# Score operands as two float32r parts in four 32-row strips, with row scores issued ahead of the scores

## The chip, the cores and the metric

One core of one Trainium2 chip runs the kernel. The metric is the device time of one execution in microseconds. Matmuls run on TensorE (PE, its weight loads PEld), reductions on VectorE (DVE), exponentials on ScalarE (ACT), splits and other element-wise work on GpSimd (POOL); SyncE (SP) issues nearly all DMAs.

## The reference

A gated cross-attention block followed by a gated feed-forward block, for 16 batches of 256 tokens, width 128, 16 heads of depth 8, and 1601 context rows per batch:

```
q = layernorm(x) @ wq.T + bq ; k = ctx @ wk.T + bk ; v = ctx @ wv.T + bv
attn = softmax(q k.T / sqrt(8))          # for each of 16 heads: 256 x 1601
x = x + tanh(g_xattn) * ((attn v) @ wd.T + bd)
s = sigmoid(layernorm(x) @ gate_W) * route ; top 2 of 8 experts, weights s / sum
x = x + tanh(g_ffn) * (sum_e gate_e * (gelu(xn W1_e + b1_e) W2_e + b2_e) + gelu(xn Ws1 + bs1) Ws2 + bs2)
```

All of it is float32, and the softmax needs q.k far more precisely than one bfloat16 product gives it. The scores are computed twice: once to find each row's maximum, once for the exponentials.

## The kernel before

The work goes in 32 steps, two for each batch; a step has 8 of the 16 heads, as four pairs of heads in two sides (side 0 and 1 are the first and second pairs of slots). Each step has these kinds of units, and one letter for each in a written order:

- **S**, row scores (`row_scores`, L1026): queries are the weights, 512 keys move; both sides go at once into one of two two-bank slots of PSUM (`b_ps`). DVE takes the maximum of a slot (`maximum`, L1244). 24 such units and 2 for the last 65 keys of all pairs (L1247) make a step. The maxima of the whole step are negated, split into three bfloat16 parts, turned on PE (**T**, L915), copied by ACT (L807), and moved by six DMAs (`move_maxima`, L451) into three rows of the query operand, against three rows of ones in the key operand.
- **P**, scores of one pair of units (`score_pair`, L1044): 128 keys are the weights, 256 queries move; four matmuls, two sides by two halves `a`, into two of the three banks of `a_ps`. The row maximum is subtracted by the three extra rows. ACT takes the exponential of each bank (L773) into `probs`. A pair waits until the first exponential of the pair before has left its bank:

```python
if at + 1 >= AB:
    pe.wait_ge(a_taken, at + 2 - AB)
```

- **V**, half of a value tile (`values`, L1062): four float32 matmuls into four 32-column groups of `o_ps`; two V in a row become one tile of full width.
- small letters: projections of keys and values (k L905, v L909), the dense layer (d L932), and the chunk's FFN (f, y, c) and query work (q).

The scores are float32 products made of bfloat16 ones. Keys and queries are each split into three bfloat16 parts (`split3` on POOL, L666 to L672), and six products of parts are kept. With 8 rows of depth for each product that is 48 rows, 51 with the maxima, in a side of 64 rows. The parts go through DRAM (L580, L582, L432) and come back in the operand's order of rows (`load_keys` L513, `load_queries` L442), some steps ahead.

The order of units on PE, ACT and DVE is the string `PLAN`, one line for each of four phases of a chunk; no scheduler changes it. The row scores of a step run beside the scores of the step before, 10 units ahead (`S_AHEAD`). Before step 0 there is a stretch with row scores alone, and in the last step no row scores are left. SP's queue runs in program order: in each step it moves outputs, stores key parts, loads operands of a later step and moves the maxima.

Of the kernel before, what the change touches and what calls it, by code (L numbers as in the profile page):

```python
# [36 lines left out]
KPART = [0, 1, 2, 0, 0, 1]  # L37
QPART = [0, 0, 0, 1, 2, 1]
SIDE = 64
ROWS = DH * len(KPART)  # L40
MROWS = ROWS + 3
KEPT = 4
PLACES = [(0, 4), (4, 6)]
Q_STORED = [(0, 3), (3, 5), (5, 6)]
# [8 lines left out]
SUNITS = FULL + QTILES  # L53
S_AHEAD = 10
# [13 lines left out]
OP_DMAS = 2 * (len(PLACES) + 1)  # L68
OUT_DMAS = 3
MAX_DMAS = 6  # L70
PART_STORES = 4
# [10 lines left out]
BF16 = mybir.dt.bfloat16  # L82

# [196 lines left out]
def score_run(n):  # L280

    s, i = n // SUNITS, n % SUNITS
    if i >= FULL:
        return s, i - FULL, None, None
    if s == 0:
        return s, i % QTILES, i // QTILES % GP, FIRST_RUNS[i // (GP * QTILES)]
    return s, i // RUNS % QTILES, i // (QTILES * RUNS), i % RUNS


def flamingo_block(nc, x, ctx_t, wq, wk, wv, wd, bq, bk, bv, bd, g_attn, g_ffn,  # L290
                   gate_w, w1, ws1, w2, ws2, b1, bs1, b2s, route, ident_in, earlier_in, pick_in, out):
    with ExitStack() as ctx:
# [6 lines left out]

        q_dram = nc.dram_tensor("q_dram", [CHUNKS, len(QPART), 64, 2, CHUNK], BF16, kind="Internal").ap()  # L300
        k_dram = nc.dram_tensor("k_dram", [2, KEPT, 64, 2, CTX], BF16, kind="Internal").ap()
# [12 lines left out]
        one, minus_half = sb("one", [128, 1]), sb("minus_half", [128, 4])  # L314
# [19 lines left out]
        q_parts = sb("q_parts", [128, 3, CHUNK], BF16)  # L334
# [3 lines left out]
        k_parts = sb("k_parts", [128, 3, CTX], BF16)  # L338
        k_row = sb("k_row", [3, CTX], BF16)
        k_op = [sb(f"k_op{i}", [128, GP, CTX], BF16) for i in range(4)]  # L340
        q_op = [sb(f"q_op{i}", [128, GP, SEQ], BF16) for i in range(4)]
# [4 lines left out]
        nm_parts = sb("nm_parts", [128, QTILES, 2, 3, GP], BF16)  # L346
        nm_t, ident_b = sb("nm_t", [6 * GP, SEQ], BF16), sb("ident_b", [128, 128], BF16)
# [8 lines left out]
        g_all = sb("g_all", [128, GELU_TILES, CHUNK])  # L356
        hid = sb("hid", [128, GELU_TILES, CHUNK])
# [53 lines left out]
        def operands_in(engine, s):  # L411

            if s == 0:
                engine.wait_ge(q0_in, 32)
                for arrived in k0_in:
                    engine.wait_ge(arrived, 16 * 2 * len(PLACES))
            else:
                engine.wait_ge(op_in[s % 4], 16 * OP_DMAS * (s // 4 + (s % 4 > 0)))

# [14 lines left out]
        def load_queries(engine, s, arrived):  # L434

            b, g = s // 2, s % 2
            queries_stored(engine, b // 2)
            qd = q_dram[b // 2, :, :, :, SEQ * (b % 2):SEQ * (b % 2) + SEQ].rearrange("n (d p) a q -> (n d) p a q",
                                                                                   p=PAIRS)
            for side in range(2):  # L440
                pairs = slice(GP * g + 2 * side, GP * g + 2 * side + 2)
                engine.dma_start(q_op[s % 4][SIDE * side:SIDE * side + ROWS, :, :],  # L442
                                 qd[:, pairs].rearrange("r p a q -> r (p a) q")).then_inc(arrived, 16)

        def move_maxima(engine, s, sides=range(2)):

            engine.wait_ge(a_taken, a_done("T", s))
            for side in sides:
                for n in range(3):
                    row, col = SIDE * side + ROWS + n, 3 * GP * side + GP * n  # L450
                    engine.dma_start(q_op[s % 4][row:row + 1, :, :], nm_t[col:col + GP, :]).then_inc(m_in[s % 2], 16)  # L451

        def set_ones(engine, buffers):

            engine.wait_ge(row_set, 1)
            for i in buffers:
                for side in range(2):
                    engine.dma_start(k_op[i][SIDE * side + ROWS:SIDE * side + MROWS, :, :],
                                     k_row[:, :].unsqueeze(1).broadcast_to([3, GP, CTX])).then_inc(k_ones[i], 16)

        def split_first_run(engine, chain, i, done, copy):
# [3 lines left out]
            whole, parts = k_t[:, k0:k0 + n_keys], [k_parts[:, part, k0:k0 + n_keys] for part in range(3)]  # L465
            copy(parts[0], whole).then_inc(chain, 1)
            engine.wait_ge(chain, done + 1)
            engine.tensor_tensor(whole, whole, parts[0], ALU.subtract).then_inc(chain, 1)
            engine.wait_ge(chain, done + 2)
            copy(parts[1], whole).then_inc(chain, 1)  # L470
            engine.wait_ge(chain, done + 3)
            engine.tensor_tensor(parts[2], whole, parts[1], ALU.subtract).then_inc(chain, 1)
# [5 lines left out]
        def _(sp):  # L478
# [26 lines left out]
            def load_keys(s, cols, arrived):  # L505
# [3 lines left out]
                for side in range(2):  # L509
                    pairs = slice(GP * g + 2 * side, GP * g + 2 * side + 2)  # L510
                    for r0, r1 in PLACES:
                        to = slice(SIDE * side + DH * r0, SIDE * side + DH * r1)
                        sp.dma_start(k_op[s % 4][to, :, cols], kd[0:DH * (r1 - r0), pairs, :, cols]  # L513
                                     .rearrange("r p a c -> r (p a) c")).then_inc(arrived, 16)
# [61 lines left out]
            def store_parts(b, cols, written):  # L576

                for a in range(2):
                    rows = slice(64 * a, 64 * a + 64)
                    sp.dma_start(k_dram[b % 2, 0:3, :, a, cols].rearrange("n r c -> r n c"),  # L580
                                 k_parts[rows, :, cols]).then_inc(written, 16)
                    sp.dma_start(k_dram[b % 2, 3, :, a, cols], k_parts[rows, 0, cols]).then_inc(written, 16)  # L582
# [35 lines left out]
            for s in range(FIRST, LAST + 1):  # L618
# [3 lines left out]
                if s == -1:  # L622
                    move_maxima(sp, 0, [0])
# [29 lines left out]
        def _(pool):  # L653
            pool.memset(one[:, :], 1.0).then_inc(ones_set, 1)
            pool.memset(minus_half[:, :], -0.5).then_inc(ones_set, 1)

            def ones(like, rows_of=slice(0, 128)):

                factor = one[rows_of, :]
                while len(factor.shape) < len(like.shape):  # L660
                    factor = factor.unsqueeze(1)
                return factor.broadcast_to(list(like.shape))

            def split3(chain, done, whole, parts):

                pool.tensor_tensor(parts[0], whole, ones(whole, slice(0, whole.shape[0])), ALU.mult).then_inc(chain, 1)  # L666
                pool.wait_ge(chain, done + 1)
                pool.tensor_tensor(whole, whole, parts[0], ALU.subtract).then_inc(chain, 1)  # L668
                pool.wait_ge(chain, done + 2)
                pool.tensor_tensor(parts[1], whole, ones(whole, slice(0, whole.shape[0])), ALU.mult).then_inc(chain, 1)  # L670
                pool.wait_ge(chain, done + 3)
                pool.tensor_tensor(parts[2], whole, parts[1], ALU.subtract).then_inc(chain, 1)  # L672
# [41 lines left out]
            def split_keys(b, i):  # L714
# [5 lines left out]
                split3(k_chain, 4 * (len(KRUN) * (b - 1) + i), k_t[:, cols], [k_parts[:, n, cols] for n in range(3)])  # L720

            def split_queries(c):
# [4 lines left out]
                split3(q_chain, 4 * c, q_t[:, :], [q_parts[:, i, :] for i in range(3)])  # L727

            pool.wait_ge(ones_set, 2)
# [5 lines left out]
            for i in (2, 3):  # L735
                split_first_run(pool, k_second, i, 4 * (i - 2),
                                lambda part, whole: pool.tensor_tensor(part, whole, ones(whole), ALU.mult))
# [28 lines left out]
        def _(act):  # L766
# [74 lines left out]
            for s in range(FIRST, LAST + 1):  # L841
                if s == 0:
                    act.wait_ge(const_in, 16 * len(consts))
                for kind, unit in ORDER[s]:
# [3 lines left out]
                    elif kind == "A":  # L848
                        aux_unit(*unit)
                        if unit == ("T", 0, 0):  # L850
                            move_maxima(act, 0, [1])
# [7 lines left out]
        def _(pe):  # L859
# [8 lines left out]
            def a_unit(kind, n, i):  # L868
# [42 lines left out]
                else:  # L911
                    pe.wait_ge(ident_cast, 1)
                    pe.wait_ge(nm_ready, n + 1)
                    for t in range(QTILES):
                        last = pe.matmul(bank[0:6 * GP, 128 * t:128 * t + 128],  # L915
                                         nm_parts[:, t].rearrange("q v n p -> q (v n p)"), ident_b[:, :],
# [92 lines left out]
            def row_scores(n):  # L1009

                s, t, p, c = score_run(n)
                slot, buf, i = b_slot(("S", n, 0)), s % 4, n % SUNITS
                if s == 0 and i == 0:
                    pe.wait_ge(q0_in, 32)
                if s == 0 and i % (GP * QTILES) == 0 and i < FULL:
                    pe.wait_ge(k0_in[c], 16 * 2 * len(PLACES))
                if s > 0 and i == 0:
                    operands_in(pe, s)
                if i < FULL:
                    parts = [(p, 0, RUN * c, RUN)]  # L1020
                else:
                    parts = [(p, REST * p, RUN * RUNS, REST) for p in range(GP)]
                for p, to, k0, n_keys in parts:
                    for side in range(2):
                        rows = slice(SIDE * side, SIDE * side + ROWS)
                        last = pe.matmul(slot[:, side, to:to + n_keys], q_op[buf][rows, p, 128 * t:128 * t + 128],  # L1026
                                         k_op[buf][rows, p, k0:k0 + n_keys], start=True, stop=True)
                last.then_inc(b_filled, 1)

            def score_pair(n):  # L1030
# [3 lines left out]
                if i == 0 and s < 4:  # L1034
                    pe.wait_ge(k_ones[buf], 32)
# [4 lines left out]
                for a in range(2):  # L1040
                    slot = 2 * (i % GP // 2) + a
# [71 lines left out]
        def _(dve):  # L1113
# [122 lines left out]
            def maximum(n):  # L1236

                s, t, p, c = score_run(n)
# [153 lines left out]
```

## Time and profile before

| | |
|---|---|
| median of 3 runs | 1252.27 us (1249.87 to 1253.99) |
| the profiled execution: span from first to last instruction | 1248.6 us |
| what the median has beyond that span | 3.7 us |
| PE, DVE, ACT, POOL busy | 1183.8, 1055.1, 1050.2, 351.0 us |
| granted TensorE clock over the span | 0.981 |

Busy time is the union of an engine's instructions. PE's matmuls overlap, so that a mean duration times the count is more than the busy time; the distance from one start to the next tells what an instruction costs. One execution was profiled; the page names the span for it, and the time that lies around the span is taken from the timed runs.

### The profile page before, as it was taken

Reading aid. Unit: us, or ns where it says so; the run is one execution under the profiler, and the core shown is the slowest. Engines: PE = TensorE matmul, PEld = TensorE weight load, DVE = VectorE, ACT = ScalarE, POOL = GpSimd, SP = SyncE. Lnnn points to the kernel's source line nnn. Section 1 sums busy time; section 2 is a strip of 40 time slices with the busy share of each in tenths; the row PEclk is TensorE's granted clock in tenths of the full one; section 3 lists DMA queues with packets and bytes.
Section 4 is the critical chain, followed back from the end, with each engine's and each line's share of the span. In section 5 each row is a group of like instructions: output and inputs, shape, how many; then the busy total and the mean of one; then the engine's idle time right before and its main releaser. Section 6 shows DMA issues by size and latency. Waiting matters only on the chain.

```text
span 1248.6 us, 31172 instructions
## 1 busy us (share of the span) xinstructions
PE 1183.8 (95%) x12116; PEld 456.4 (37%) x12116; DVE 1055.1 (85%) x1346; ACT 1050.2 (84%) x1964; POOL 351.0 (28%) x359
## 2 busy tenths in 40 slices
PE   3888999989999999999999999999999999999988
PEld 1422333333434333343334433343333433343325
DVE  6898889989888998989898898989889898989503
ACT  1178879899998999989998899989999899988983
POOL 3461331505252143504324052521425032010100
PEclk7799989999999999999999999999999999999999
DMA  7795337463554545552564635545465535430100
GB/s 174 190 185 122 90 63 160 82 138 89 123 133 80 119 103 114 138 106 81 118 137 89 137 90 133 127 88 123 87 136 116 111 93 117 99 63 19 43 1 18
DMA packets 65573, 132.15 MB, mean 106 GB/s; under 512 B 13713, under 2 KB 40666, under 8 KB 62450
## 3 DMA queue, kind: packets, MB, share of 16 engines
q1 hardware_dynamic: 64494, 129.41, 46.3%
q8 instruction: 96, 1.57, 0.6%
q10 hardware_dynamic: 932, 0.75, 0.2%
q14 instruction: 51, 0.42, 0.1%
HBM read 86.58 MB, written 42.84 MB: 104 GB/s over the span
## 4 chain that ended last, share of the span: by engine, by line
PE 78%; DVE 11%; issue 5%; ACT 4%; DMA 1%; SPq 1%; POOL 0%; ACTq 0%; POOLq 0%; DVEq 0%
PE o_ps L1062 31%; PE a_ps L1044 18%; PE b_ps L1026 14%; DVE run_max L1244 8%; PE a_ps L909 5%; PE a_ps L905 3%; ACT probs L773 2%; PE b_ps L1003 2%; PE a_ps L898 2%; ACT L788 1%; PE b_ps L932 1%; PE a_ps L880 1%; PE a_ps L877 1%; PE a_ps L889 1%; ACT hid L822 1%
## 5 line engine op out<-in xcount | busy, mean ns | idle before, releaser
L773 ACT ACTIVATE probs<-a_ps 128x512 f32<-128x512 f32 (+1 forms) x1664 | 901.9, 595 | 107.5 <-PE a_ps L1044 93.0
L1244 DVE TENSOR_REDUCE run_max<-b_ps 128x2 f32<-128x1024 f32 x767 | 896.6, 1217 | 97.3 <-PE b_ps L1026 89.5
L1062 PE MATMUL o_ps<-probs,v_op 128*32 128x256 f32 (+1 forms) x5368 | 502.0, 445 | 1.3 <-ACT probs L773 0.6
L1044 PE MATMUL a_ps<-q_op,k_op 51*128 51x256 bf16 (+1 forms) x3328 | 326.9, 275 | 20.6 <-ACT probs L773 16.8
L1026 PE MATMUL b_ps<-k_op,q_op 48*128 48x512 bf16 x2046 | 313.7, 338 | 19.7 <-DVE run_max L1244 15.9
L1044 PEld LDWEIGHTS a_ps<-q_op,k_op 51*128 51x128 bf16 (+1 forms) x3328 | 107.7, 96 | 348.2 <-ACT probs L773 305.1
L1062 PEld LDWEIGHTS o_ps<-probs,v_op 128*32 128x32 f32 x5368 | 107.2, 108 | 184.0 <-issue 111.5
L1026 PEld LDWEIGHTS b_ps<-k_op,q_op 48*128 48x128 bf16 x2046 | 86.6, 94 | 139.5 <-DVE run_max L1244 82.1
L666 POOL TENSOR_TENSOR k_parts<-k_t,one 128x400 bf16<-128x400 f32 (+1 forms) x60 | 51.4, 856 | 241.1 <-ACT k_t L794 211.6
L677 POOL TENSOR_TENSOR rstd_q<-rstd_q,minus_half 128x4 f32<-128x4 f32 x8 | 8.7, 1083 | 271.8 <-DVE rstd_q L1141 271.8
L905 PE MATMUL a_ps<-kctx,wk_s 128*128 128x400 f32 (+3 forms) x128 | 61.7, 565 | 6.6 <-DMA bk_s<-bk 5.2
L799 ACT ACTIVATE v_op<-a_ps 128x512 f32<-128x512 f32 x64 | 32.9, 518 | 40.8 <-PE a_ps L909 37.9
L909 PE MATMUL a_ps<-wv_s,vctx 128*128 128x128 f32 (+1 forms) x416 | 64.1, 294 | 0.0
L909 PEld LDWEIGHTS a_ps<-wv_s,vctx 128*128 128x128 f32 (+1 forms) x416 | 51.5, 193 | 18.8 <-ACT probs L773 10.1
L668 POOL TENSOR_TENSOR k_t<-k_t,k_parts 128x400 f32<-128x400 f32 (+1 forms) x60 | 56.9, 948 | 4.7
L672 POOL TENSOR_TENSOR k_parts<-k_t,k_parts 128x400 bf16<-128x400 f32 (+1 forms) x60 | 53.6, 894 | 4.7
L670 POOL TENSOR_TENSOR k_parts<-k_t,one 128x400 bf16<-128x400 f32 (+1 forms) x60 | 51.0, 850 | 4.7
L794 ACT ACTIVATE k_t<-a_ps,bk_s 128x401 f32<-128x401 f32 (+2 forms) x64 | 38.5, 602 | 13.3 <-PE a_ps L905 12.8
L666 POOL TENSOR_TENSOR q_parts<-q_t,one 128x512 bf16<-128x512 f32 x7 | 7.3, 1039 | 133.2 <-ACT q_t L813 133.2
L1247 DVE TENSOR_REDUCE run_max<-b_ps 128x8 f32<-128x520 f32 x64 | 41.7, 693 | 3.4 <-PE b_ps L1026 3.2
L706 POOL TENSOR_TENSOR attn<-num,den_all 128x256 f32<-128x256 f32 x15 | 10.9, 728 | 112.5 <-DMA den_all<-r_dram 68.4
L712 POOL TENSOR_TENSOR hid<-hid,g_all 128x2048 f32<-128x2048 f32 x7 | 31.8, 4539 | 7.7 <-ACT hid_s L824 7.7
(131 smaller groups left out, 594.2 us busy)
## 6 DMA issues: line engine op xcount, KB each, us to landing
k_op<-k_dram SPq DMA_DIRECT2D x62, 400.2 KB, 6.5
k_dram<-k_parts SPq DMA_DIRECT2D x30, 600.4 KB, 6.4
vctx<-ctx_t SPq DMA_DIRECT2D x16, 800.5 KB, 4.4
k_op<-k_dram SPq DMA_DIRECT2D x62, 200.1 KB, 6.8
kctx<-ctx_t SPq DMA_DIRECT2D x15, 800.5 KB, 4.8
o_dram<-o_s SPq DMA_DIRECT2D x30, 256.0 KB, 2.1
g_all<-g_dram SPq DMA_DIRECT2D x14, 512.0 KB, 5.8
k_dram<-k_parts SPq DMA_DIRECT2D x30, 200.1 KB, 5.8
```

Source lines behind the costliest of these rows:

```text
L666: pool.tensor_tensor(parts[0], whole, ones(whole, slice(0, whole.shape[0])), ALU.mult).then_inc(chain, 1)
L668: pool.tensor_tensor(whole, whole, parts[0], ALU.subtract).then_inc(chain, 1)
L670: pool.tensor_tensor(parts[1], whole, ones(whole, slice(0, whole.shape[0])), ALU.mult).then_inc(chain, 1)
L672: pool.tensor_tensor(parts[2], whole, parts[1], ALU.subtract).then_inc(chain, 1)
L773: act.activation(probs[0:keys, unit % PB, :], a_ps[at % AB][0:keys, :], ACT.Exp, scale=SCALE).then_inc(a_taken, 1)
L905: last = pe.matmul(bank[:, 0:n_keys], wk_s[:, :], kctx[:, k0:k0 + n_keys], start=True, stop=True)
L909: last = pe.matmul(bank[0:KEYS[t], 128 * (t % 4):128 * (t % 4) + 128], vctx[:, 128 * t:128 * t + KEYS[t]], wv_s[:, :], start=True, stop=True)
L1026: last = pe.matmul(slot[:, side, to:to + n_keys], q_op[buf][rows, p, 128 * t:128 * t + 128], k_op[buf][rows, p, k0:k0 + n_keys], start=Tru ...
L1044: last = pe.matmul(a_ps[(at + side) % AB][0:KEYS[t], SEQ * a:SEQ * a + SEQ], k_op[buf][rows, slot, 128 * t:128 * t + KEYS[t]], q_op[buf][r ...
L1062: last = pe.matmul(o_ps[32 * j:32 * j + 32, cols], v_op[s // 2 % 2][0:KEYS[t], t, GP * (s % 2) + j, :], probs[0:KEYS[t], unit % PB, cols], ...
L1244: dve.tensor_reduce(run_max[:, t, :, p, c:c + 1].rearrange("q v o -> q (v o)"), slot[:, :, :], AX.X, ALU.max).then_inc(b_taken, 1)
L1247: dve.tensor_reduce(run_max[:, t, :, :, RUNS], slot[:, :, 0:GP * REST].rearrange("q v (p k) -> q v p k", p=GP), AX.X, ALU.max).then_inc(b_ ...
```

## The change

Each operand is split into two float32 parts of 12 significant bits, by a multiplication with 4097 and three subtractions. Three products of parts are kept (first with first, second with first, first with second): 24 rows, 27 with the maxima, in a strip of 32 rows. Each of the four pairs of slots has a strip of its own, so the operand tiles have two halves `a` instead of four slots, in float32, and the matmuls read them as float32r. A score pair uses two strips (`h` and `2 + h`), and so does a row-score unit. In the written order S stands in front of P, and `row_units` chooses for each S of a step the two strips which the neighbouring P doesn't use. The last 66 keys have four units in place of two, 28 units in all, and `S_AHEAD` is 12. DMAs: keys 8 for a step in place of 4, queries 4 for 2, maxima 4 for 6, key stores 2 for 4 per batch. `k_row` (the ones) lies in the tile `g_all`.

```diff
-KPART = [0, 1, 2, 0, 0, 1]
-QPART = [0, 0, 0, 1, 2, 1]
-SIDE = 64
+SPLITTER = 4097.0
+KPART = [0, 1, 0]
+QPART = [0, 0, 1]
+STRIP = 32
...
-S_AHEAD = 10
+SUNITS = FULL + 2 * QTILES
+TAIL = 66
+S_AHEAD = 12
...
 PLAN = (
-    "PSVPVSPSkVPSVPSVPSVPSkSPVVPSkSPVVPSVPSVPSVPVSPSkSPVVSPSvPSVVPSTVVPSdPvSPVVPSvPSVVSPSVPVv",
-    "SSPVVPycPSVVSPyPcSPVVPSycSPVVPSVPSVPSVPSVPSVPSVPSVSPVSPycPSTVVPSVPSVPSVPSVPSfVPSVPSfSPSVV",
-    "PVSPVkSPSkPVVPkVPSVPSVPVPSVPSVPSVPSVPSfVPSVPSVPSVPSVPVSPSfffSSTffSPVdSVPSVPSVPSVPSVPSkSPVV",
-    "PSVPVSSPvqSPVVPSVPVSPSvPSVVPSvPSVVPSVPSVPSVPSvVPSSPVVPSVPSVPSVPSTVSPqSPVVPSVPSVPSVPSV",
+    "SPVSPVSSPkVSPVSPVSPVSPkSPVVSPkSPVVSPVSPVSPVPVSSPkSPVVSSPvSPVVSPTVVSPdPvSPVVSPvSPVVSSPVSPVv",
+    "SSPVVSPycSPVVSPySPcSPVVSPycSPVVSPVSPVSPVSPVSPVSPVSPVSPVSPycSPTVVSPVSPVSPVSPVSPfVSPVSPfSSPVV",
+    "PVSPVkSSPkPVVSPkVSPVSPVPVSPVSPVSPVSPVSPfVSPVSPVSPVSPVSPVSSPfffSSTffSPVdSVPSVPSVPSVPSVPSkSPVV",
+    "SPVSPVSSPvqSPVVSPVSPVSSPvSPVVSPvSPVVSPVSPVSPVSPvVSPSPVVSPVSPVSPVSPTVSPqSPVVSPVSPVSPVSPV",
 )
...
+def row_units():
+    units = {}
+    for i in range(FULL):
+        units[i] = (i % QTILES, i // QTILES // 2 % 2, i // QTILES % 2, FIRST_RUNS[i // (GP * QTILES)])
+    for i in range(FULL, SUNITS):
+        units[i] = (i % QTILES, (i - FULL) // QTILES, None, None)
...
+    events = [event for s in ORDER for event in ORDER[s]]
+    for k, (kind, n) in enumerate(events):
+        if kind == "S" and n >= SUNITS:
+            choice = left[n // SUNITS]
+            near = [m % 2 for other, m in (events[k + 1], events[k - 1]) if other == "P"]
+            h = 1 - near[0] if near else int(len(choice[1]) > len(choice[0]))
+            units[n] = choice[h if choice[h] else 1 - h].pop(0)
+    return units
...
+            def split2(chain, done, whole, parts):
+                scaled(parts[1], whole).then_inc(chain, 1)
+                pool.wait_ge(chain, done + 1)
+                pool.tensor_tensor(parts[0], parts[1], whole, ALU.subtract).then_inc(chain, 1)
                 pool.wait_ge(chain, done + 2)
+                pool.tensor_tensor(parts[0], parts[1], parts[0], ALU.subtract).then_inc(chain, 1)
                 pool.wait_ge(chain, done + 3)
+                pool.tensor_tensor(parts[1], whole, parts[0], ALU.subtract).then_inc(chain, 1)
...
             def row_scores(n):
-                    for side in range(2):
-                        rows = slice(SIDE * side, SIDE * side + ROWS)
-                        last = pe.matmul(slot[:, side, to:to + n_keys], q_op[buf][rows, p, 128 * t:128 * t + 128],
-                                         k_op[buf][rows, p, k0:k0 + n_keys], start=True, stop=True)
+                    for side in range(2):
+                        rows = slice(STRIP * (2 * side + h), STRIP * (2 * side + h) + ROWS)
+                        last = pe.matmul(slot[:, side, to:to + n_keys],
+                                         q_op[buf][rows, a, 128 * t:128 * t + 128].bitcast(F32R),
+                                         k_op[buf][rows, a, k0:k0 + n_keys].bitcast(F32R), start=True, stop=True)
...
             def score_pair(n):
                     for side in range(2):
-                        rows = slice(SIDE * side, SIDE * side + MROWS)
+                        j = 2 * side + i % GP // 2
+                        rows = slice(STRIP * j, STRIP * j + MROWS)
                         last = pe.matmul(a_ps[(at + side) % AB][0:KEYS[t], SEQ * a:SEQ * a + SEQ],
-                                         k_op[buf][rows, slot, 128 * t:128 * t + KEYS[t]],
-                                         q_op[buf][rows, slot, :], start=True, stop=True)
+                                         k_op[buf][rows, a, 128 * t:128 * t + KEYS[t]].bitcast(F32R),
+                                         q_op[buf][rows, a, :].bitcast(F32R), start=True, stop=True)
```

## Rows read from the trace of the kernel before

**Rows 1.** Page, part 1: busy time, share of the span, instructions.

```profile
PE 1183.8 (95%) x12116; PEld 456.4 (37%) x12116; DVE 1055.1 (85%) x1346; ACT 1050.2 (84%) x1964; POOL 351.0 (28%) x359
```

**Rows 2.** Busy time by engine in one stretch of four steps.

```profile
core 0: us, PE busy (x) PEld busy (x) DVE busy (x) ACT busy (x) POOL busy (x), PEclk, DMA share, GB/s
639.00:784.00 145.00, 143.87 (x1504) 55.51 (x1502) 130.13 (x165) 131.03 (x246) 46.14 (x46) 1.00 0.51 113
```

**Rows 3.** Page, part 4: the chain that ended last, by line.

```profile
PE o_ps L1062 31%; PE a_ps L1044 18%; PE b_ps L1026 14%; DVE run_max L1244 8%; PE a_ps L909 5%; PE a_ps L905 3%; ACT probs L773 2%; PE b_ps L1003 2%; PE a_ps L898 2%; ACT L788 1%; PE b_ps L932 1%; PE a_ps L880 1%; PE a_ps L877 1%; PE a_ps L889 1%; ACT hid L822 1%
```

**Rows 4.** Waits: who for whom, us in total, times, longest.

```profile
PEld a_ps L1044 <- ACT probs L773: 305.1, 570, 1.7
...
ACT probs L773 <- PE a_ps L1044: 93.0, 232, 3.2
DVE run_max L1244 <- PE b_ps L1026: 89.5, 165, 2.1
...
PEld a_ps L1044 <- DMA q_op<-nm_t: 4.6, 5, 1.2
```

**Rows 5.** Timeline of PE, one cycle: start, duration, engine, line, operation, shapes.

```profile
605.50 0.39 PE L1044 MATMUL a_ps<-q_op,k_op 51*128 51x256 bf16 x4
605.73 0.38 PE L1026 MATMUL b_ps<-k_op,q_op 48*128 48x512 bf16 x2
606.04 0.64 PE L1062 MATMUL o_ps<-probs,v_op 128*32 128x256 f32 x8
606.61 0.28 PE L1044 MATMUL a_ps<-q_op,k_op 51*128 51x256 bf16 x2
```

**Rows 6.** Timeline of PE at 606.9 us: the second half of that pair, and S.

```profile
606.73 0.27 PE L1044 MATMUL a_ps<-q_op,k_op 51*128 51x256 bf16 x2
606.84 0.38 PE L1026 MATMUL b_ps<-k_op,q_op 48*128 48x512 bf16 x2
```

**Rows 7.** Timeline of PE: the two halves of a float32 key projection.

```profile
609.39 0.60 PE L905 MATMUL a_ps<-kctx,wk_s 128*128 128x400 f32 x1
...
609.83 0.50 PE L905 MATMUL a_ps<-kctx,wk_s 128*128 128x400 f32 x1
```

**Rows 8.** Timeline of ACT and PE where P waits for an exponential.

```profile
884.79 0.60 ACT L773 ACTIVATE probs<-a_ps 128x512 f32<-128x512 f32 x1
...
885.44 0.39 PE L1044 MATMUL a_ps<-q_op,k_op 51*128 51x256 bf16 x4
...
885.87 0.60 ACT L773 ACTIVATE probs<-a_ps 128x512 f32<-128x512 f32 x1
```

**Rows 9.** Timeline of DVE: two maxima, one behind the other.

```profile
606.23 1.22 DVE L1244 TENSOR_REDUCE run_max<-b_ps 128x2 f32<-128x1024 f32 x1
...
607.36 1.21 DVE L1244 TENSOR_REDUCE run_max<-b_ps 128x2 f32<-128x1024 f32 x1
```

**Rows 10.** Groups by line and shape: busy, mean ns, idle time before.

```profile
L1244 DVE TENSOR_REDUCE run_max<-b_ps 128x2 f32<-128x1024 f32 x767 | 896.6, 1217 | 97.3 <-PE b_ps L1026 89.5
...
L1247 DVE TENSOR_REDUCE run_max<-b_ps 128x8 f32<-128x520 f32 x64 | 41.7, 693 | 3.4 <-PE b_ps L1026 3.2
```

**Rows 11.** Groups of POOL's key splits; the copies of the maxima, first to last.

```profile
L668 POOL TENSOR_TENSOR k_t<-k_t,k_parts 128x400 f32<-128x400 f32 x45 | 42.5, 946 | 3.5
...
L672 POOL TENSOR_TENSOR k_parts<-k_t,k_parts 128x400 bf16<-128x400 f32 x45 | 40.2, 893 | 3.5
L666 POOL TENSOR_TENSOR k_parts<-k_t,one 128x400 bf16<-128x400 f32 x45 | 38.6, 857 | 146.9 <-ACT k_t L794 118.8 <-DVE nm_parts L1266 22.6 <-ACT probs L773 5.5
L670 POOL TENSOR_TENSOR k_parts<-k_t,one 128x400 bf16<-128x400 f32 x45 | 38.2, 848 | 3.5
...
L807 ACT ACTIVATE nm_t<-a_ps x32: 356/361/372, 59.6 to 1174.9; 24x256 bf16<-24x256 f32 x32
```

**Rows 12.** Timeline of SP's queue: loads of operands, move of the maxima.

```profile
604.70 3.81 SPq L451 DMA_DIRECT2D q_op<-nm_t  x6
...
628.87 1.71 SPq L513 DMA_DIRECT2D k_op<-k_dram  x4
630.68 0.85 SPq L442 DMA_DIRECT2D q_op<-q_dram  x2
```

More of the change, by code:

```diff
@@ L333, in flamingo_block @@
         q_t = sb("q_t", [128, CHUNK])
[L334 removed]
+        q_parts = sb("q_parts", [128, 2, CHUNK])
         kctx, vctx = sb("kctx", [128, CTX]), sb("vctx", [128, CTX])
         k_t = sb("k_t", [128, CTX])
[L338 to L341, printed above, removed]
+        k_parts = sb("k_parts", [128, KEPT, CTX])
+        k_op = [sb(f"k_op{i}", [128, 2, CTX]) for i in range(4)]
+        q_op = [sb(f"q_op{i}", [128, 2, SEQ]) for i in range(4)]
         v_op = [sb(f"v_op{i}", [128, KTILES, PAIRS, 32]) for i in range(2)]
@@ L439, in load_queries, with move_maxima @@
                                                                                    p=PAIRS)
-            for side in range(2):
[L441 to L445, printed above, removed]
+            for j in range(GP):
+                engine.dma_start(q_op[s % 4][STRIP * j:STRIP * j + ROWS, :, :],
+                                 qd[:, GP * g + j]).then_inc(arrived, 16)
+        def move_maxima(engine, s, strips=range(GP)):
             engine.wait_ge(a_taken, a_done("T", s))
[L448 to L451, printed above, removed]
+            for j in strips:
+                engine.dma_start(q_op[s % 4][STRIP * j + ROWS:STRIP * j + MROWS, :, :],
+                                 nm_t[6 * j:6 * j + 6, :]).then_inc(m_in[s % 2], 16)
         def set_ones(engine, buffers):
@@ L508, in load_keys @@
                 kd = k_dram[b % 2].rearrange("n (d p) a c -> (n d) p a c", p=PAIRS)
-                for side in range(2):
-                    pairs = slice(GP * g + 2 * side, GP * g + 2 * side + 2)
+                for j in range(GP):
                     for r0, r1 in PLACES:
-                        to = slice(SIDE * side + DH * r0, SIDE * side + DH * r1)
-                        sp.dma_start(k_op[s % 4][to, :, cols], kd[0:DH * (r1 - r0), pairs, :, cols]
-                                     .rearrange("r p a c -> r (p a) c")).then_inc(arrived, 16)
+                        to = slice(STRIP * j + DH * r0, STRIP * j + DH * r1)
+                        sp.dma_start(k_op[s % 4][to, :, cols], kd[0:DH * (r1 - r0), GP * g + j, :, cols]
+                                     ).then_inc(arrived, 16)
             def load_operands(s):
@@ L719, in split_keys @@
                 cols = slice(KRUN[i][0], KRUN[i][0] + KRUN[i][1])
-                split3(k_chain, 4 * (len(KRUN) * (b - 1) + i), k_t[:, cols], [k_parts[:, n, cols] for n in range(3)])
+                split2(k_chain, 4 * (len(KRUN) * (b - 1) + i), k_t[:, cols], [k_parts[:, n, cols] for n in range(KEPT)])
             def split_queries(c):
@@ L726, in split_queries @@
                     queries_stored(pool, c - 1)
-                split3(q_chain, 4 * c, q_t[:, :], [q_parts[:, i, :] for i in range(3)])
-            pool.wait_ge(ones_set, 2)
+                split2(q_chain, 4 * c, q_t[:, :], [q_parts[:, i, :] for i in range(2)])
+            pool.wait_ge(ones_set, 3)
             for i in range(2):
@@ L735, in _ @@
             for i in (2, 3):
-                split_first_run(pool, k_second, i, 4 * (i - 2),
-                                lambda part, whole: pool.tensor_tensor(part, whole, ones(whole), ALU.mult))
+                split_first_run(pool, k_second, i, 4 * (i - 2), scaled)
             for s in range(FIRST, LAST + 1):
```

130 lines of the change are left out of this document (61 added, 69 removed).

## The prediction

> **What bounds the kernel now.** I read the busy shares of the page first, then one stretch of four steps, then the chain and the waits, and last the order of single instructions. Three engines are near each other: PE 95%, DVE 85%, ACT 84% of the span [rows 1]. The steady part is closer still: in 145.0 us, four steps long, PE is busy 143.9, ACT 131.0, DVE 130.1 us [rows 2]. So TensorE sets the pace, 1.1 us of 145 idle, and the others stand only 14 to 15 us behind it. The chain agrees: values, scores and row scores on PE, then the maxima on DVE [rows 3]. Yet ACT and DVE wait for PE only 93 and 90 us in the whole run [rows 4]: what PE saves beyond that comes back as PE waiting.
>
> The smallest cycle is one score pair P, one row-score unit S and half a value tile V, 1.11 us from P to P: P to S 0.23, S to V 0.31, V to the next P 0.57 [rows 5]. In P the two 64-row sides run together, and the second half (256 columns) starts 0.12 after the first; S, in the same rows, starts 0.11 after that [rows 5, 6]. So 256 bfloat16 columns cost 0.11 and 512 cost 0.21; S to V (0.31) is 0.21 and 0.10 for the change of tiling. P and S together hold PE 0.54 us.
>
> **Part by part.** *Fewer rows.* Six products of 8 rows become three, so both passes fit into 32-row strips, two for each instruction pair; DRAM and operand bytes stay equal (half the rows, twice the width). A shorter row count saves no time by itself; what counts is that S in two strips can run beside P in the two others.
>
> *The price of the new operand type* is the unknown. The trace has no float32r instruction. Bounds from rows: a column costs at least 0.42 ns (bfloat16, 0.11 for 256) and at most 0.85 ns, as in each half of the float32 K product (609.39 to 609.83 is 0.44, less 0.10 of load, for 400 columns) [rows 6, 7]. A float32 product runs as two instructions, and two clocks a column may be its high and low half and no limit of the read; float32r is one instruction on already short operands, so I take the bfloat16 price, 0.11 and 0.21. For the weight load after a change of tiling, the first K half takes 0.60 and the second 0.50, so 128 float32 columns show 0.10 in the open; the two bfloat16 halves of P differ by 0.01 (0.28 and 0.27) [rows 5 to 7]. The new weights are four bytes wide, so I take 0.10.
>
> *The block S and P.* With S first and P beside it: load 0.10, P's halves 0.11 and 0.11 with 0.01 between them (the second load, 0.10, lies under the first half), tiling change 0.10: 0.43 us instead of 0.54. S ends earlier (0.10 + 0.21). A gain of 0.11 wherever PE is the limit.
>
> *ACT's loop.* P(n+1) waits until the first exponential of pair n has left its bank. Where that wait decides, the trace shows the loop whole: exponential from 884.79, 0.60 long; P at 885.44, 0.05 behind it; P's third matmul ends 0.12 + 0.27 later; the next exponential starts at 885.87, 0.04 behind: 1.08 us [rows 5, 6, 8]. That is now hidden below PE's 1.11. After the change the weights of P load behind the same wait, 0.09 dearer: 0.60 + 0.05 + 0.48 + 0.04 = 1.17. DVE's loop is 1.13 per unit (606.23 to 607.36) [rows 9].
>
> *The sum over four steps.* The order string gives 104 pairs. In 47 places exactly V and S stand between two pairs: PE would need 0.57 + 0.43 = 1.00, but ACT's loop of 1.17 decides, against 1.11 now: 47 x 0.06 = +2.8 us. Of the old neighbours of S and P (91 pairs) 44 are then left, with a projection, a whole value tile or FFN work between, where PE stays the limit: 44 x -0.11 = -4.8. Eight more pairs gain a neighbour in the new order, 0.43 against 0.33 alone (0.12 + 0.11 + 0.10): +0.8. Five pairs and 13 units still stand alone, each with 0.09 of dearer load: +0.5 and +1.2. Together +0.5; the 1.1 us of PE's idle time [rows 2] falls into the new slack: -0.6 us of 145.
>
> *What is hidden.* Four tail reductions of 264 elements replace two of 520: at 1.04 ns an element ((1217 - 693) / 504) 427 ns each, 16 x 427 - 8 x 693 = +1.3 us in four steps [rows 10]; DVE has 15 us idle there, and as the floor of the whole it would matter only if PE fell by 14. Splits on POOL go from 3.54 us a run to at most 4 x 0.95 [rows 11]; POOL is busy 28% [rows 1], so nothing, and if its cover went, 1.0 us a batch. SP issues eight key loads for four (0.43 each), four query loads for two (0.43), four maxima moves for six (0.63) [rows 12]: +1.7 + 0.85 - 1.3 = +1.3 us a step, ahead of the maxima of the same step in the queue; loads run some steps ahead. The move itself becomes 1.3 us shorter, and P's wait for it (4.6 us in all [rows 4]) mostly goes: -3.
>
> *The ends.* The first 60 us are row scores against DVE's pace: zero, give or take 2. In the last step no S stands beside P; 26 pairs at ACT's loop: +2. The maxima copies run from 59.6 to 1174.9, 31 steps, 7.75 groups of four [rows 11]. 7.75 x -0.6 - 3 + 2 = -6. Against the profiled span of 1248.6 that is 1242.9; the median of the timed runs lies 3.7 above that span, so **1246 us**.
>
> **Rivals.** (1) *The new weights load as cheaply as bfloat16.* Then the block is 0.34, ACT's loop stays 1.08 and the plain places go at DVE's 1.13: 47 x 0.02 - 44 x 0.20 - 1.1 = -9 in four steps, -65 us, less what DVE and ACT lose around long PE work (they have 14 us in 145 to give): 1195. For it: float32r is one instruction. Against it: every four-byte load in the trace is dear. The Trainium skill (TensorE: Matmul & The Clock Gate, section Weight-path perf modes) says that loads of 128 weights get a fast path unless their type is float32; read by the letter the new type would have it. The rows of K and P show the two cases, 0.10 and 0.01, and none shows float32r.
>
> (2) *The other side: four-byte moving columns take two clocks*, as all streamed float32 in the trace does. Block 0.10 + 0.43 + 0.01 + 0.10 = 0.64, ACT's loop 0.60 + 0.05 + 0.70 + 0.04 = 1.39: 47 x 0.28 + 44 x 0.10 + 8 x 0.31 + 5 x 0.31 + 13 x 0.31 = 25 us in four steps, 190 in all: 1440. With my sum near zero it decides from a few per cent above one clock a column. Against it: the halves of a float32 product explain the two clocks without it. The Trainium skill (SBUF — State Buffer, section A bandwidth-pool intuition that's wrong) prices TensorE's moving read at two bytes a lane and clock; by that sentence this rival would be the forecast. The trace agrees with its figure for bfloat16 and cannot separate the two readings for float32.
>
> (3) *The strips overlap less than meant*: P's second half is let in only when S, issued before it, has ended. The block is then 0.10 + 0.21 + 0.11 + 0.10 = 0.52, 0.53 with a start: nearly nothing for PE, and ACT's dearer loop stays: +2.8 - 0.4 + 1.6 + 1.7 - 1.1 = 4.6 in four steps, +36: 1285. For it: no row here shows a matmul that ends before one issued ahead of it. Against it: the two sides of P, in different rows of the array, stand as x2 in one 0.28 us [rows 5]; nothing there waits for the other side's end.
>
> **Chances.** Forecast 0.44 (own range 1230 to 1264, from 0.02 us more or less in the loop at 47 places and 7.75 groups, 7 us, and twice that for stalls in the long places); rival 1 0.27 (1176 to 1215); rival 3 0.13 (1268 to 1292); rival 2 0.16. A measurement of this kernel can tell about 0.3%, 3.8 us, from no change. Faster: 0.24 of the forecast and all of rival 1, 0.51. Within it: 0.10. Slower: 0.10 of the forecast and rivals 2 and 3, 0.39. Range 1176 to 1292: the forecast, rival 1 and rival 3, short of their edges.
>
> **What will show it.** Right: one PE start for S and P's first half within some hundredths; the first float32r matmul after V about 0.1 longer than the second; P's halves 0.11 to 0.13 apart; in V-S-P places a distance of 1.17 and PE idle before P, released by ACT; projections' places 0.11 shorter; PE busy below 140 us in 145, ACT's waits for PE shifted to PE's waits for ACT. Wrong: P's halves 0.21 apart (rival 2), loads of 0.01 and DVE without gaps (rival 1), P's second half starting at S's end (rival 3).

## The result and the profile after

The changed kernel takes 1463.26 us (median of 4 runs, 1459.67 to 1471.24) against 1252.17 us: ratio 1.17, 95% interval 1.1663 to 1.1737. It is 211 us slower, far above the forecast range (1176 to 1292).

The page of the changed kernel: busy time (part 1), and TensorE's granted clock in 40 equal slices of the span, 9 for full speed (2.4 GHz), 5 for half (1.2 GHz).

```profile
PE 1371.1 (93%) x12120; PEld 661.1 (45%) x12120; DVE 1085.4 (74%) x1411; ACT 1058.7 (72%) x1964; POOL 380.5 (26%) x360
...
PEclk7775577987999999999999998999999998589689
```

The kernel before, on its page:

```profile
PEclk7799989999999999999999999999999999999999
```

ACT and DVE have little more work than they had (8 and 30 us) [rows 1]; PE is busy 187 us longer, with only four matmuls more. The second line shows one reason: the granted clock, 0.981 over the span before, is 0.870 now (0.879 in the other three executions). It stands at its lower level for 382 us of the span, 49 before (sums of the clock records). Three stretches of the changed kernel, the columns as in [rows 2]:

```profile
109.50:194.80 85.30, 81.30 (x512) 30.91 (x514) 53.28 (x67) 46.01 (x87) 9.78 (x10) 0.50 0.40 88
597.00:760.40 163.40, 156.35 (x1502) 78.11 (x1502) 133.46 (x173) 132.10 (x246) 49.94 (x46) 0.96 0.50 100
1089.90:1204.80 114.90, 110.04 (x1099) 54.83 (x1098) 97.83 (x126) 96.03 (x182) 37.53 (x37) 1.00 0.49 100
```

In the first, 85 us long, PE is busy 95% of the time and the clock is at half throughout. The last has full clock and three steps. The same three steps before:

```profile
928.40:1034.50 106.10, 105.65 (x1099) 41.02 (x1098) 95.32 (x120) 95.81 (x182) 33.97 (x37) 1.00 0.47 109
```

So there are two losses: a clock that falls, and steps that are longer at full clock too.

The waits of the changed kernel, against [rows 4]: PE is now the one that others wait for, and it waits for them as well.

```profile
ACT probs L781 <- PE a_ps L1053: 252.8, 376, 3.7
...
DVE run_max L1257 <- PE b_ps L1034: 193.5, 285, 3.8
PEld b_ps L1034 <- DVE run_max L1257: 193.4, 274, 1.7
...
PEld a_ps L1053 <- DMA q_op<-nm_t: 13.3, 6, 2.8
```

Single instructions at full clock show that the prices were read rightly. PE in the changed kernel, where S and P can start together, and then where P came later:

```profile
802.05 0.50 PE L1034 MATMUL b_ps<-k_op,q_op 24*128 24x512 f32 x2
802.05 0.50 PE L1053 MATMUL a_ps<-q_op,k_op 27*128 27x256 f32 x4
802.48 0.38 PE L917 MATMUL a_ps<-wv_s,vctx 128*128 128x128 f32 x1
...
803.57 0.49 PE L1034 MATMUL b_ps<-k_op,q_op 24*128 24x512 f32 x2
803.78 0.39 PE L1053 MATMUL a_ps<-q_op,k_op 27*128 27x256 f32 x2
...
804.00 0.28 PE L1053 MATMUL a_ps<-q_op,k_op 27*128 27x256 f32 x2
```

S and P start at one time, and the next unit follows 0.43 us later, the forecast block. The first half of P takes 0.39, the second 0.28: 0.10 of weight load in the open, as for float32, where bfloat16 showed 0.01. The second half starts 0.22 after the first, 0.10 of load and 0.12 for 256 columns: one column per clock, so float32r streams at the bfloat16 rate. ACT's loop in the changed kernel, answering to [rows 8]:

```profile
1093.76 0.60 ACT L781 ACTIVATE probs<-a_ps 128x512 f32<-128x512 f32 x1 [0.39 <-PE a_ps L1053]
...
1094.94 0.60 ACT L781 ACTIVATE probs<-a_ps 128x512 f32<-128x512 f32 x1
```

1.18 us from one first exponential to the next; 1.17 had been worked out.

**Where the time is.** The medians differ by 211 us, the profiled spans (1469.4 and 1248.6) by 221. Of these spans, the time to the first copy of the maxima grew from 59.6 to 68.1, that after the last from 73.7 to 82.2, and the 31 steps between them from 1115.3 to 1319.1, by 204. Four steps without any half clock take 156.4 us (runs e3 and e10 below) against 144.9: 7.75 x 11.5 = 89 us. The other 115 us are the clock, with some 13 us of waits for the move of the maxima among them. A second count is near that: between 95 and 1390 us the clock is at half for 311 us, in which 133 pairs start, 2.34 us for each; in the other 983 us 657 pairs start, 1.50 for each; 133 x 0.84 = 112.

### The profile page after: what moved, and what is told of

It is laid out like the page before. It is cut to its first block, busy times and chain, and to the rows that moved or that the text cites. A ratio compares the mean times of both kernels' runs of the same rounds, so it can differ in the third digit from the quotient of the medians.

```text
span 1469.4 us, 31338 instructions
## 1 busy us (share of the span) xinstructions
PE 1371.1 (93%) x12120; PEld 661.1 (45%) x12120; DVE 1085.4 (74%) x1411; ACT 1058.7 (72%) x1964; POOL 380.5 (26%) x360
## 4 chain that ended last, share of the span: by engine, by line
PE 71%; DVE 16%; issue 5%; ACT 3%; DMA 2%; ACTq 1%; SPq 1%; POOL 0%; POOLq 0%; DVEq 0%
PE o_ps L1071 27%; PE b_ps L1034 19%; DVE run_max L1257 13%; PE a_ps L1053 11%; PE a_ps L917 4%; PE a_ps L913 3%; ACT probs L781 2%; PE a_ps L906 2%; DMA q_op<-nm_t 2%; PE b_ps L1011 1%; PE a_ps L885 1%; SPq L463 1%; ACTq L471 1%; PE a_ps L888 1%; PE a_ps L897 1%
## 5 line engine op out<-in xcount | busy, mean ns | idle before, releaser
L1071 PE MATMUL o_ps<-probs,v_op 128*32 128x256 f32 (+1 forms) x5368 | 566.1, 496 | 0.9 <-ACT probs L781 0.6
L1034 PE MATMUL b_ps<-k_op,q_op 24*128 24x512 f32 (+1 forms) x2048 | 455.6, 483 | 38.8 <-DVE run_max L1257 34.9
L1053 PE MATMUL a_ps<-q_op,k_op 27*128 27x256 f32 (+1 forms) x3328 | 454.2, 354 | 28.6 <-ACT probs L781 14.4
L1034 PEld LDWEIGHTS b_ps<-k_op,q_op 24*128 24x128 f32 x2048 | 193.4, 202 | 476.7 <-issue 230.9
L1053 PEld LDWEIGHTS a_ps<-q_op,k_op 27*128 27x128 f32 (+1 forms) x3328 | 269.9, 200 | 96.3 <-ACT probs L781 64.8
L671 POOL TENSOR_TENSOR k_parts<-k_t,splitter 128x400 f32<-128x400 f32 (+3 forms) x62 | 52.6, 848 | 284.8 <-ACT k_t L802 256.6
L1253 DVE TENSOR_REDUCE run_max<-b_ps 128x4 f32<-128x264 f32 x128 | 54.7, 432 | 78.4 <-PE b_ps L1034 78.3
L677 POOL TENSOR_TENSOR k_parts<-k_parts,k_t 128x400 f32<-128x400 f32 (+1 forms) x60 | 62.6, 1043 | 4.7
L681 POOL TENSOR_TENSOR k_parts<-k_t,k_parts 128x400 f32<-128x400 f32 (+1 forms) x60 | 62.3, 1039 | 4.7
L679 POOL TENSOR_TENSOR k_parts<-k_parts 128x400 f32<-128x400 f32 (+1 forms) x60 | 62.3, 1039 | 4.7
```

The costliest lines, as they stand in the source:

```text
L671: return pool.tensor_tensor(part, whole, splitter[:, :].broadcast_to(list(whole.shape)), ALU.mult)
L677: pool.tensor_tensor(parts[0], parts[1], whole, ALU.subtract).then_inc(chain, 1)
L679: pool.tensor_tensor(parts[0], parts[1], parts[0], ALU.subtract).then_inc(chain, 1)
L681: pool.tensor_tensor(parts[1], whole, parts[0], ALU.subtract).then_inc(chain, 1)
L1071: last = pe.matmul(o_ps[32 * j:32 * j + 32, cols], v_op[s // 2 % 2][0:KEYS[t], t, GP * (s % 2) + j, :], probs[0:KEYS[t], unit % PB, cols], ...
```

## The experiments

Four kernels first, to tell the type from the rows and the pauses. Theory 1 is that few rows in use let the clock fall, the main rival that the four-byte type costs.

**e1, bfloat16 in the strips.**

```diff
-F32R = mybir.dt.float32r
+F32R = mybir.dt.bfloat16
-SPLITTER = 4097.0
+SPLITTER = 1.0
...
-        k_op = [sb(f"k_op{i}", [128, 2, CTX]) for i in range(4)]
+        k_op = [sb(f"k_op{i}", [128, 2, CTX], BF16) for i in range(4)]
```

(and so for the other operand and part tiles, the maxima and the ones, with a tile of their own.)

> The changed kernel with bfloat16 operands (two bfloat16 parts, so the scores are less exact) in the same four strips, the same order and overlap. Theory 1 (thin pieces of work with short PE pauses let the clock fall, whatever the type): the granted clock stays below 0.93 and the time is 1300 to 1420. Rival A (the four-byte type is what costs, through its 0.10 us weight loads, its ACT loop and the pauses these make): clock above 0.96, the first matmul after a change of tiling only 0.01 longer than the next, time about 1180 to 1230.

1300.23 us, ratio 1.0401 (1.0371 to 1.0431), clock 0.945. Neither theory holds alone: the loads are cheap (at 901.12 a unit S right behind a change of tiling takes 0.39 us, the next one 0.38), the clock still falls, for 143 us in all, and the time lies at the lower edge of theory 1's range and 70 us above rival A's. The type costs about 160 of the 211 us; yet with cheap loads the strips are still no gain. Much of what the type costs is clock. Here the 31 steps take 1160.1 us, 44.8 more than before; at full clock four of them take 147.6, so that 7.75 x 2.7 = 21 us are no clock. Of the 115 us some 24 are left, with the same 24 and 27 rows.

**e2, fewer rows in the kernel before.**

```diff
-KPART = [0, 1, 2, 0, 0, 1]
-QPART = [0, 0, 0, 1, 2, 1]
+KPART = [0, 1, 0]
+QPART = [0, 0, 1]
-KEPT = 4
-PLACES = [(0, 4), (4, 6)]
-Q_STORED = [(0, 3), (3, 5), (5, 6)]
+KEPT = 2
+PLACES = [(0, 2), (2, 3)]
+Q_STORED = [(0, 2), (2, 3)]
```

> The kernel before with three products of two bfloat16 parts instead of six of three (24 and 27 rows in each 64-row side, scores less exact); order, sides and instruction counts as before. Theory 1 in its strong form (fewer rows in use let the clock fall): clock below 0.95 and more than 1300. Rival B (rows do not matter, PE's pauses do): clock 0.98 as before, time 1240 to 1253, since no matmul becomes shorter.

1356.02 us, ratio 1.0848 (1.0799 to 1.0896), clock 0.882. No strip, no float32r, no other order; PE's matmuls are the same in number, columns and order, only 24 and 27 rows high instead of 48 and 51. The clock stands at half for 321 us, 140 of them in one piece with PE busy 96%:

```profile
100.00:240.00 140.00, 134.30 (x846) 35.13 (x842) 79.80 (x91) 74.63 (x138) 22.64 (x25) 0.50 0.16 40
```

Rival B fell. Nor does a fall need a pause here: at 639 us the clock drops after 7 us in which PE was busy throughout. At full clock the four steps of e2 take 144.7 us (144.9 before): its whole loss is the clock.

**e3, maxima ahead of the gates on SP's queue.**

```diff
-                if s % 4 == 2 and 0 <= (s - 6) // 4 < CHUNKS - 1:
-                    spread_gates((s - 6) // 4)
                 if 0 < s + 1 < STEPS:
                     move_maxima(sp, s + 1)
+                if s % 4 == 2 and 0 <= (s - 6) // 4 < CHUNKS - 1:
+                    spread_gates((s - 6) // 4)
```

It goes at pauses like this one of the changed kernel, in which the clock falls to half, at 891.1 us, for 10 us:

```profile
889.40 0.50 PE L1034 MATMUL b_ps<-k_op,q_op 24*128 24x512 f32 x2
891.85 0.80 PE L1053 MATMUL a_ps<-q_op,k_op 27*128 27x256 f32 x4 [1.95 <-DMA q_op<-nm_t]
```

> The changed kernel with the move of the maxima issued on SP ahead of the spread of the gates. The waits of 1.4 to 2.5 us before the first pair of a step (seven of them) should go. Theory 1 (each pause lets the clock fall): the half-clock stretches at these places go with them, about 35 us of half clock, and the time falls by 20 to 35 us, to about 1435. Rival C (the clock falls for other reasons): the waits go, the half-clock stretches stay in number, time 1450 or more.

1444.33 us, ratio 1.1554 (1.1454 to 1.1654), clock 0.901 in one execution and 0.880 in the other: between the two forecasts. The waits go, and 19 us with them. Six of the changed kernel's 28 falls come in these waits or just behind them, between 400 and 1220 us, with 51 us at half; in the profiled execution of e3 two falls of 3 us are left near that place. But the clock still falls 21 times, nearly all at other places: the pause sets off a fall, but it is not the cause that there are so many.

**e4, S in the strips of its pair.**

```diff
-            h = 1 - near[0] if near else int(len(choice[1]) > len(choice[0]))
+            h = near[0] if near else int(len(choice[1]) > len(choice[0]))
```

> The changed kernel with each row-score unit in the same two strips as its neighbouring pair, so that S and P run one after the other. At full clock the block of S and P costs 0.64 instead of 0.43. Theory 1 (the pauses of a PE that runs ahead let the clock fall): PE has hardly a pause left, the clock is above 0.95, the time 1320 to 1400, below the changed kernel. Rival A (the price of the type itself): no gain at the clock, 100 to 160 us longer than the changed kernel.

1893.45 us, ratio 1.5147 (1.5092 to 1.5201), clock 0.663: a miss for both. I had looked for a busy PE to hold the clock. PE is busy 97%, and the clock is at half for 1277 us, 433 of them in one piece:

```profile
80.00:513.00 433.00, 422.19 (x2365) 196.37 (x2366) 226.19 (x274) 210.35 (x388) 85.27 (x84) 0.50 0.35 65
```

So it is not PE's idle time. Nor is it the rows of a single matmul alone: those are the same as in the changed kernel, where 382 us are at half. The edit changes only that S and P use two strips one after the other and not four at once. Where the clock is full, its steps take 37.5, 40.2 and 43.6 us in three of the four phases, against 35.7, 38.3 and 41.1 with the overlap (e3): the overlap of S and P is real and is worth about 2 us a step.

**e5, zeros in the added rows.** e2, with matmuls of 48 and 51 rows again, of which 24 hold zeros in both operands.

```diff
-ROWS = DH * len(KPART)
+LOADED = DH * len(KPART)
+ROWS = 2 * LOADED
...
+                pool.memset(k_op[i][:, :, :], 0.0).then_inc(zeroed, 1)
```

> The kernel before with three products of two parts (as the run with 24 and 27 rows), but each matmul again addresses 48 and 51 rows: 24 of them hold zeros in both operands. A few more us at the start for the clearing. Theory 1 (the number of rows that a matmul addresses decides over the clock): clock back to about 0.97, time 1250 to 1275. Rival D (what counts is data that toggles): clock and time as with 24 and 27 rows, 0.88 and 1356.

1261.31 us, ratio 1.0074 (1.0046 to 1.0102), clock 0.982, steps of 33.4, 34.6, 38.6 and 38.4 us like the kernel before. The stretch that was at half clock in e2:

```profile
100.00:240.00 140.00, 128.58 (x1402) 44.55 (x1404) 123.54 (x139) 120.17 (x228) 37.78 (x42) 0.99 0.31 73
```

846 matmul records there, 1402 here. This pair of runs settles the cause for the old order: the rows that a matmul addresses count, and whether data or zeros stand in the added ones does not. What e5 lies above the kernel before arises at the start, where the operands are cleared (first copy of the maxima at 69.9 us, 59.6 before).

**e6, a full-height filler in the changed kernel.**

```diff
+                if n >= SUNITS + S_TURN:
+                    keep_busy(1, slot[:, 1, :])
```

> The changed kernel with one useless matmul over all 128 rows (256 bfloat16 columns) in front of every row-score unit; its result is overwritten. At full clock it costs 0.21 us of PE time each, 23 us in four steps. Theory 1 (rows in use decide over the clock, and the lost clock is over half of the loss): clock above 0.95, time 1340 to 1420, below the changed kernel in spite of more work. Rival E (the loss is in the loops, the clock only follows PE's idle time): time 1480 or more, by the added work.

1521.60 us with a clock of 0.905 in the faster of its two executions, 1556.15 us with 0.881 in the other, which was profiled (370 us at half). The time is in rival E's range, though four steps at full clock take 167.7 us against 156.4, half of the price that was reckoned. The filler did not hold the clock: theory 1 had promised more, and why so little of it came is open. That a filler over all rows is no remedy at this dose is all that it shows.

**e7 and e8, which loop holds the steps.** Both start from e1.

```diff
# e7
-                                      slot[:, :, :], AX.X, ALU.max).then_inc(b_taken, 1)
+                                      slot[:, :, 0:256], AX.X, ALU.max).then_inc(b_taken, 1)
# e8
-            act.activation(probs[0:keys, unit % PB, :], a_ps[at % AB][0:keys, :], ACT.Exp,
+            act.activation(probs[0:keys, unit % PB, 0:256], a_ps[at % AB][0:keys, 0:256], ACT.Exp,
```

> The bfloat16 strips with each full maximum taken over half of its columns (the other half is left out), which takes 0.5 us off DVE per unit. It asks what holds the steps at 33 to 40 us where PE has slack. Theory 2 (ACT's loop around three banks holds them): steps at full clock stay within 0.5 us, time within 20 us of 1300. Rival F (DVE's 1.13 us per unit holds them): steps 2 us shorter, 40 us or more off the time.

> The bfloat16 strips with each exponential over half of its columns (the other half of the weights is constant), which takes 0.2 us off each exponential. Theory 2 (ACT's loop holds the steps): the smallest distance of pairs falls from 1.08 to about 0.9 and steps at full clock get 1 to 3 us shorter unless the clock falls more often. Rival F (DVE): steps at full clock unchanged.

e7: 1216.72 us, 0.9716 (0.9657 to 0.9775), clock 0.972, four steps at full clock 140.9 us (32.6, 32.8, 37.7, 37.7) against 147.6 in e1: DVE holds the steps, as rival F said. The rows and the strips are those of e1, yet the half clock falls from 143 to 68 us. e8: 1246.51 us, 0.995 (0.9908 to 0.9992), clock 0.930, 34.9, 38.0 and 35.9 us in the three phases that have a step at full clock, against 36.1, 39.4 and 38.7, and the commonest distance of pairs falls from 1.08 to 0.91: ACT holds them too, as theory 2 said. So each loop holds back 1 to 3 us a step, neither alone. Once PE has slack, DVE and ACT are the bound, and four steps of e1 are no shorter than those of the kernel before (147.6 against 144.9).

**e9 to e11, rows of zeros in the strips.** S addresses 29 rows and P 32; e10 adds the order of e3, e11 has bfloat16 besides.

```diff
-ROWS = DH * len(KPART)
-MROWS = ROWS + 3
+LOADED = DH * len(KPART)
+ROWS = STRIP - 3
+MROWS = STRIP
```

> The changed kernel with five rows of zeros added to each strip: S addresses 29 rows instead of 24, P 32 instead of 27 (the maxima move to the last three rows). Nothing else changes but some us of clearing at the start. Theory 1 (rows addressed decide over the clock, and the lost clock is over half of the loss): clock above 0.94, time 1320 to 1400. Rival G (the rows still are too few, or it is not the rows in this kernel): clock below 0.90 and 1430 or more.

> The changed kernel with the same rows of zeros and the maxima moved ahead of the gates on SP's queue. Theory 1: the clock at 0.95 or more, 10 to 25 us below the kernel with the rows of zeros alone; what is left above 1252, about 60 us or more, is the price at full clock of the four-byte loads in ACT's loop. Rival G: as with the rows of zeros alone within 15 us.

> As the run before (rows of zeros, maxima first), with bfloat16 operands in the strips. Theory 2 (at full clock strips and overlap gain nothing by themselves, because the loops of ACT and DVE hold the steps, and the four-byte loads cost 50 us or more): clock above 0.96, time 1245 to 1270, within 1.5% of the kernel before. Rival A (cheap loads let the overlap pay): below 1220.

e9: 1442.16 us, ratio 1.153 (1.1471 to 1.1588), clock 0.892 (0.906 in the other execution), 312 us at half instead of 382: rival G's case, in time and in the profiled clock. Five rows more take back 21 us, and a strip has no more to give. e10: 1406.68, 1.1246 (1.1224 to 1.1269), clock 0.926: 35 us below e9, more than either forecast, but short of theory 1's clock; both remedies together take back 57 us. e11: 1299.35, 1.0388 (1.0344 to 1.0432), clock 0.949: above theory 2's range, and far above rival A's. It is no faster than e1 (1300.23): with bfloat16 the two remedies take nothing back. e10 has four steps in a row without half clock, from one copy of the maxima to that four steps on:

```profile
411.25 0.36 ACT L821 ACTIVATE nm_t<-a_ps 24x256 f32<-24x256 f32 x1
...
567.65 0.36 ACT L821 ACTIVATE nm_t<-a_ps 24x256 f32<-24x256 f32 x1
```

The same in the kernel before:

```profile
348.65 0.36 ACT L807 ACTIVATE nm_t<-a_ps 24x256 bf16<-24x256 f32 x1
...
493.50 0.36 ACT L807 ACTIVATE nm_t<-a_ps 24x256 bf16<-24x256 f32 x1
```

156.4 and 144.9 us. With bfloat16 (e11) four such steps take 147.7 (39.5, 38.7, 33.5, 36.1). So of the 11.5 us the four-byte type costs 8.7, and the strips with their order and tail units 2.8.

**e12, the kernel before with the edit of e3.**

> The kernel before with the maxima moved ahead of the gates on SP's queue. Its waits for that move are 4.6 us in all. If they go: 2 to 5 us faster, 1246 to 1250. If the wait is taken over by the gates or by PE's own pace: no change.

1249.93 us, ratio 0.9991 (0.9975 to 1.0007): no change that can be told. P's wait for the move is gone from the list, but each four steps take the 145 us that they took.

**e13 and e14, P ahead of S.** e10 and e11 with each SP of the order string turned into PS, 99 times.

```diff
-    "SPVSPVSSPkVSPVSPVSPVSPkSPVVSPkSPVV...
+    "PSVPSVSPSkVPSVPSVPSVPSkPSVVPSkPSVV...
```

> The changed kernel with rows of zeros and maxima first, and with each neighbouring S behind its pair instead of in front of it (every SP in the order string becomes PS). It asks why four steps at full clock take 156.4 us instead of 145.0. Theory 3 (S in front makes the pair wait for DVE's slot as well as for ACT's bank, so the two loops add up): four steps at full clock fall to 150 to 153 us. Rival H (the order does not matter, the four-byte load in ACT's loop does): they stay at 155 us or more.

> The same with bfloat16 operands. Theory 3: four steps at full clock fall from 147.7 us to 143 to 145, to the kernel before or below it, and the time to 1250 to 1280 if the clock is no lower. Rival H: 147 us or more; what is left above 145.0 is then the two tail units more and DVE's pace.

e13: 1409.33 us, 1.1262 (1.1076 to 1.1448); four steps at full clock 35.5 + 38.7 + 41.1 + 41.1 = 156.4. e14: 1294.76 us, 1.0347 (1.0301 to 1.0392); 33.2 + 36.5 + 39.2 + 38.4 = 147.3. The order does not matter to half a microsecond; theory 3 fell. No version here beats the kernel before and computes all of it.

## Why the prediction was wrong

*What bounds the kernel* stood: PE sets the pace, ACT and DVE are close behind, and what PE saves comes back as waiting. e7 shows the last point: with half of each maximum left out, e1 is 84 us faster.

*The price of the type* was right in every part: a column per clock, 0.10 of load in the open, a block of 0.43, no wait of P's second half for S. Rival 2 (two clocks a column) came nearest to the time, 1440 against 1463, by a mechanism that the rows refute. The Trainium skill's price of two bytes a lane and clock for the moving read, given there for bfloat16 (SBUF — State Buffer, section A bandwidth-pool intuition that's wrong) is no limit here: the 256 columns of four bytes took 0.12. The Trainium skill's rule on fast weight loads (TensorE: Matmul & The Clock Gate, section Weight-path perf modes) holds if float32r stands on the side of float32: 0.10 in the open, against 0.01 for bfloat16. Rival 1 fell with that, and e1 and e11 (1300 and 1299) show that its 1195 was too low even for cheap loads. Rival 3 fell with the 0.43.

*The step that failed* is that every duration was carried over at the clock of before: a change of the clock was put at nothing, without a reason, in the forecast and in all three rivals. It begins with "A shorter row count saves no time by itself". In the old order it costs time by itself. e2 is that step alone: half the rows, the same instructions, 8.5% slower, all of it clock; e5 gives the rows back as zeros and the loss is gone. In the changed kernel the clock, with the waits for the maxima, is 115 of the 221 us between the profiled spans. Most of that does not come from the rows alone: with bfloat16 in the same strips and the same rows the half clock falls from 382 to 143 us and some 24 of the 115 us are left (e1), five rows more bring it only to 312 (e9), and without overlap it is 1277 (e4). So what float32r does to the clock in these strips weighs most, and by which way (its longer loads, the slower pace, the pauses) is not settled; e6, the filler, is the miss that says so. The new type in the old order and the 64-row sides was not run. "PE busy below 140 us in 145" was no sign of anything: PE is busy 93% of the span, and slow.

*The sum at full clock* was mis-sized as well: -0.6 us in four steps, measured +11.5, or 89 us in all, which by itself would have left the range. Three steps of each kernel at full clock (from 928.4 before, 1089.9 after) divide it. Forty distances of pairs with half a value tile between them grew from 44.6 to 49.7 us in sum, 0.13 each and not 0.06: the shortest distance was put in for all, but ACT's dearer loop also meets late slots from DVE (a unit S that waits for DVE until 1100.80 stands in a distance of 1.67). The 13 with a whole tile grew from 18.8 to 19.2; they had been counted among the places that would gain 0.11, yet in the old order they had mostly no S beside them. The 24 with projections or FFN work between grew from 44.3 to 47.5. A single key projection with its neighbours did become shorter, from 1.98 to 1.88, as reckoned; but the old order had put its S elsewhere, and over all of them PE was not the limit. Nothing of the -4.8 came.

*What was hidden* stayed hidden, with one exception: the move of the maxima became 0.7 us shorter on the queue (3.09 for 3.81), but P's wait for it grew from 4.6 to 13.3 us. It stands behind the spread of the gates on SP's queue, as before, and SP's own wait for the first transfer of the gates grew from 42.0 to 67.2 us in the same seven places. The ends cost 8.5 us each and not 0 and 2; in the last the clock is at half for 17 us, 4 before.

## What to carry to other kernels

Durations of matmuls hold only at their clock: before making matmuls thinner, or packing them into strips, try the thin shape alone in the old schedule and read the granted clock, not PE's busy share. Where products must be thin, rows of zeros that fill the old height cost nothing in the steps (e5: 144.9 us for four, as before); they need a height to fill, and in a strip of 32 rows there was little of it (e9). And where three engines stand within 10% of each other, a saving on one is worth what the loops of the other two leave of it: sum the loops from release to release, then count in how many places each one decides.

## What the runs showed of the hardware

The granted clock went with the rows that the matmuls address, with data or zeros in the added ones: 0.882 with 24 and 27 rows, 0.982 with 48 and 51, 24 of them zeros, in programs that are equal but for the clearing at the start (e2, e5). Equal rows did not mean an equal clock: with the same 24 and 27 in strips it was 0.663 (e4), 0.870 (the changed kernel), 0.945 (e1) and 0.972 (e7). It stays at half through 433 us in which PE is busy 97% (e4). In the changed kernel it fell in pauses of PE too, as at 891 us in the wait for the move of the maxima; in e2 it fell at 639 us without one.

A float32r matmul streams one column per clock of 2.4 GHz: 0.12 us for 256 columns (0.107 at that clock, and the start), and 512 take 0.39 us from start to end where the load is hidden, as with bfloat16 (0.38). A pass of a float32 product takes about twice as long for a column (0.34 us for 400 columns [rows 7]). The weight load of float32r is that of float32: 0.10 us in the open for 128 columns. Two matmuls in two strips ran beside two in the other strips with no loss that the rows show (0.43 us for the block).
